# New instruction orders on four engines in a two-layer graph kernel, distance operands ahead of the gate roundings

## The chip, the cores and the metric

The kernel runs on the 8 cores of one Trainium2 chip. Each core works alone on 4 of the 32 graphs, with the same program; nothing is exchanged between cores. The metric is the device time in microseconds (us) of the slowest core.

## The reference, cut to what matters

```python
h = max(layernorm(x), 0)                       # (32 graphs, 256 nodes, 128 features)
# layer 0, added to x
xc     = h^T
c1     = relu(bn1(conv1 @ xc))
x_conv = relu(bn2(conv1d(c1, 17 taps)) + xc)^T
s      = h @ w_se.T + b_se                     # 3 numbers a node
A      = exp(-(|s_n|^2 + |s_m|^2 - 2 s_n.s_m)) * adj
x_nmp  = A @ relu(h @ w_msg.T + b_msg)
gi, gh = [x_conv, x_nmp] @ w_ih.T + b_ih,  h @ w_hh.T + b_hh
r, z   = sigmoid(gi_r + gh_r), sigmoid(gi_z + gh_z)
x      = x + (1 - z) * tanh(gi_n + r * gh_n) + z * h
# layer 1, added to x
h2  = max(layernorm(x), 0)
S   = (h2 @ W_a) @ (h2 @ W_a)^T, divided by its row norms on both sides
att = softmax(where(adj > 0, leaky(S, -0.2), -9e15))
x   = x + elu(att @ h2 + bias)
```

## The kernel before

A core takes its 4 graphs (numbered 0 to 3) as two pairs. All data of a core fits in SBUF, so nothing is tiled over time: each step of the reference is one small helper, called for a graph `b` or a pair `k`, and each engine has one list of such calls, written out by hand. An engine executes its list strictly in order. Every helper begins with waits on semaphores that the helpers it depends on have raised; so the order of each list, and nothing else, decides what a late operand holds up. Eight PSUM banks are shared by the products through tables (`BANK_...`); where a bank is used again, the PE list holds an extra wait for the reader of its old contents.

Products that need fp32 precision are made of reduced-precision (f32r) products of a rounded part and a rest: `x_hi` is the value rounded, `x_lo` what is left, and a product is hi*hi + hi*lo + lo*hi. So each weight and each operand needs a rounding (`..._rounded`, on ScalarE as an activation Copy or on VectorE as a cast) and a subtraction (`..._rest`, on VectorE).

The steps that the prediction speaks of:

- Start: `stats1`, `aggregates1`, `xn1_` (VectorE) and `rstd1_` (GpSimd) make the first layer norm. `hT_(b)` transposes it on TensorE, `h_cols(b)` copies it out with the relu (line 224 on ScalarE). `conv1(b)` (line 1105) follows, then `c1_cols(b)` (line 473) and `c1_hi(b)` (line 480) on ScalarE. `bias_high` and `bias_low` split the bias row for `messages(b)` (lines 1112 and 1115), whose columns `messages_out(b)` and `emb_(b)` (line 733) read.
- The 17-tap convolution works on even and odd columns with sums of neighbouring taps: `tap_sums`, `sums_rounded`, `sums_rest` for the shared sums (`c2_sh`, `c2_sl`), `even_...` and `odd_...` for single taps, `c1_d`, `d_hi`, `d_lo`, `c1_lo` for its input. Its products are `conv2_common`, `conv2_even`, `conv2_odd` (all line 1146), 26 products of 128x256 in each pair for each of the three terms. `common_` and `conv2_cols` take the result away.
- Distances: `emb_high`, `emb_low`, `square_high`, `square_low` (VectorE) fill the tile `lr`, `lrT_(k)` transposes it (line 1122), `dist_operands(k)` copies it into `dl` and `dr` with four ScalarE instructions (line 495), `dist(b)` is the product (line 1131), `exp_dist(b)` and `edge_product(b)` give `edge`, and `nmp(b)` (line 1139) multiplies it with the messages.
- Gates: `gate_rounded(part)` (line 221, tile `g_wh`) waits for the DMA of `g_w`, the 576 KB of gate weights; `gate_z_h`, `gate_r_c` and the like are products of three instructions each (lines 1086 to 1088); `update`, `reset`, `hn_`, `candidate_tanh` (ScalarE), `gated`, `candidate`, `keep_`, `new_state` (VectorE) finish the new state.
- Second layer and end: `stats2`, `xn2_`, `h2b_(b)` (line 858), `h2T_`, `h2_cols`, `xp`, `xp_cols`, `xp_scaled(3)` (line 865), `scores`, `row_norms`, `leaky`, `scaled` (line 870), `masked` (line 877), `prob_` (line 550), `probT_`, `probT_cols`, `pv`, `u_exp_`, `u_neg_`, `elu_`, `result`, and the store of each graph by SyncE.

All loads are issued in the first 8 us by SyncE and ScalarE and are not touched by the change.

Of the kernel before, what the change touches and what calls it, by code (L numbers as in the profile page):

```python
# [23 lines left out]
HH, HL, LH = range(3)  # L24
# [20 lines left out]
BANK_HT = (0, 1, 4, 2)  # L45
BANK_CONV1 = (0, 1, 4, 5)
BANK_MSG = (2, 3, 6, 2)
BANK_SIDES = (2, 0)
BANK_DIST = (2, 3, 5, 1)
BANK_NMP = (1, 5, 2, 4)  # L50
BANK_HN = (0, 5, 4, 6)
BANK_R = (5, 1, 6, 0)
BANK_ZI = (3, 2, 5, 2)
BANK_GRU = (0, 0, 6, 6)
BANK_H2T = (1, 3, 2, 4)
BANK_XP = (3, 5, 2, 4)
BANK_SCORE = (4, 5, 5, 2, 2, 6, 0, 4)
BANK_IMAG = (0, 0, 1, 2)
BANK_RROW = (0, 0, 0, 0)
BANK_PROB = (6, 4, 3, 2, 1, 6, 2, 0)  # L60
BANK_PV = (5, 6, 0, 4, 1, 6, 2, 1)
BANK_COMMON = (1, 6)
BANK_CONV2 = (0, 3)

def build(nc, x0, x1_in, x23, adj, adj_t, front, bias, w_a, att_in, w_taps0, w_taps1, w_taps2, w_taps3, w_gates, out):
# [6 lines left out]
    with ctx:  # L72
# [303 lines left out]
        def _(pool):  # L376
# [70 lines left out]

            identity()
            conv_pads()
            dist_constants()  # L450
            late_constants()
# [3 lines left out]
            rstd1_(2)  # L455
            rstd1_(3)
            gate_consts()
# [10 lines left out]
        def _(act):  # L468
# [104 lines left out]
            c1_hi(1)  # L573
            even_rounded(act, 0)
            d_hi(act, 0)
            even_rounded(act, 1)
            messages_out(act, 1)
            odd_rounded(act, 0)
            sums_rounded(act, 3)
            odd_rounded(act, 1)  # L580
            messages_out(act, 0)
            gate_rounded(act, 2)
            h_rounded(act, 1)
            gate_rounded(act, 0)
            dist_operands(0)
            gate_rounded(act, 1)
            exp_dist(0)
            exp_dist(1)
            h_rounded(act, 0)
            h_cols(act, 2)  # L590
            c1_cols(2)
            common_(0)
            n_rounded(act, 0)
            c1_hi(2)
            h_cols(act, 3)
            n_rounded(act, 1)
# [57 lines left out]
            prob_(2, 0)
            leaky(3, 1)
# [17 lines left out]
        def _(dve):  # L673
# [255 lines left out]
            stats1(2)
# [636 lines left out]
```

## Time and profile before

| | us |
|---|---|
| median of 3 runs | 74.79 (74.2 to 80.28) |
| the profiled execution, its device time | 73.74 |
| span of its slowest core (core 3), first to last instruction | 71.8 |
| spans of all eight cores | 70.9 to 71.8 |
| outside the span: 73.74 - 71.8 | 1.94 |

Busy time in that span: TensorE's products 65.2 us (91%), VectorE 58.8 (82%), ScalarE 45.8 (64%), GpSimd 15.5 (22%). All times in a timeline count from the start of the core's span. In a timeline row the first number is the start, the second the duration; neighbouring instructions overlap, so the next may start before the duration is over. A bracket at the end of a row gives the idle time of the engine ahead of it and what ended it. The rows themselves are in a section below.

### The profile page before, as it was taken

The page shows a single profiled execution, that of the slowest core. Times are in us where ns is not written, and L with a number is a line of the kernel's source. Part 1 is how long each engine was busy: PE and PEld are TensorE (multiplying, and loading weights), DVE is VectorE, ACT ScalarE, POOL GpSimd, SP SyncE. Part 2 cuts the span into 40 slices and gives each one's busy share as a digit, 9 for nine tenths or more (in the row PEclk, how much of TensorE's full clock was granted, in tenths as well). Part 3 has the DMA queues.
Part 4 walks back from the last instruction along what each step waited for, and adds up shares of the span by engine and source line. Part 5 has one row for each costly group of instructions (what it writes and reads, how often), then busy time and mean ns, then how long its engine had stood idle before and what let it go on. Part 6 is the DMA issues. An engine that isn't in the chain of part 4 may idle for free.

```text
span 71.8 us, 1649 instructions; the slowest of 8 cores (70.9 to 71.8 us)
## 1 busy us (share of the span) xinstructions
PE 65.2 (91%) x466; PEld 60.8 (85%) x466; DVE 58.8 (82%) x221; ACT 45.8 (64%) x130; POOL 15.5 (22%) x56
## 2 busy tenths in 40 slices
PE   4998979998899999999999999999999999789800
PEld 4996869997899999999999999989999779687600
DVE  0089899999599996978995748988789999999970
ACT  0992599539953807499422540266959789999940
POOL 5878000409400000000005000600342343300000
PEclk9999999999999999999999999999999999999998
DMA  0988999998200000000000000000000000002122
GB/s 4 210 174 234 331 319 278 295 333 325 78 8 0 0 5 0 9 0 0 0 0 0 0 0 0 9 0 0 0 0 5 0 0 9 0 0 73 61 73 85
DMA packets 2788, 5.24 MB, mean 73 GB/s; under 512 B 315, under 2 KB 1500, under 8 KB 2780
## 3 DMA queue, kind: packets, MB, share of 16 engines
q1 hardware_dynamic: 2592, 4.99, 23.7%
q10 hardware_dynamic: 188, 0.15, 0.6%
q8 instruction: 4, 0.07, 0.3%
q14 instruction: 4, 0.03, 0.1%
HBM read 4.61 MB, written 0.52 MB: 72 GB/s over the span
## 4 chain that ended last, share of the span: by engine, by line
PE 59%; DMA 15%; ACT 9%; SPq 5%; DVE 4%; issue 3%; DVEq 1%
PE bank L1146 16%; DMA g_w<-w_gates_dram 15%; PE bank L1086 6%; PE bank L1087 6%; PE bank L1088 6%; PE bank L1139 5%; PE bank L1297 4%; ACT edge L550 3%; PE bank L1293 3%; PE bank L1131 2%; ACT xn L556 2%; PE bank L1115 1%; PE bank L1105 1%; ACT raw L221 1%; ACT dr L495 1%
## 5 line engine op out<-in xcount | busy, mean ns | idle before, releaser
L393 POOL TENSOR_TENSOR var<-mv,eps 128x2 f32<-128x2 f32 x4 | 1.0, 239 | 27.9 <-DVE mv L844 27.9
L1092 PE MATMUL bank<-bias_ones 128*128 128x128 f32 x24 | 5.4, 416 | 1.0 <-DVE bias_ones L905 1.0
L1092 PEld LDWEIGHTS bank<-bias_ones 128*128 128x128 f32 x24 | 5.1, 321 | 1.0 <-DVE bias_ones L905 1.0
L1146 PE MATMUL bank<-cv_hi,c_wl 128*128 128x256 f32 x34 | 5.4, 285 | 0.0
L1146 PE MATMUL bank<-cv_lo,c_wh 128*128 128x256 f32 x34 | 5.3, 286 | 0.0
L1318 PE MATMUL bank<-r_t,raw 128*128 128x128 f32 x32 | 4.9, 287 | 0.1
L1146 PE MATMUL bank<-cv_hi,c_wh 128*128 128x256 f32 x34 | 4.9, 283 | 0.0
L399 POOL TENSOR_TENSOR imag<-mag,half 128x2 f32<-128x2 f32 x4 | 2.8, 689 | 9.3 <-ACT adjT L540 9.3
L1318 PEld LDWEIGHTS bank<-r_t,raw 128*128 128x128 f32 x32 | 4.1, 191 | 0.6 <-ACT raw L221 0.6
L1146 PEld LDWEIGHTS bank<-cv_hi,c_wl 128*128 128x128 f32 x34 | 4.6, 189 | 0.0
L1146 PEld LDWEIGHTS bank<-cv_lo,c_wh 128*128 128x128 f32 x34 | 4.6, 189 | 0.0
L1146 PEld LDWEIGHTS bank<-cv_hi,c_wh 128*128 128x128 f32 x34 | 4.5, 189 | 0.0
L1297 PE MATMUL bank<-z_t 128*128 128x256 f32 x16 | 4.4, 389 | 0.0
L550 ACT ACTIVATE edge<-edge,rmin 128x256 f32<-128x256 f32 x8 | 4.0, 506 | 0.5 <-DVE rmin L877 0.5
L1139 PE MATMUL bank<-edge,msg 128*128 128x256 f32 x16 | 4.0, 384 | 0.0
L525 ACT ACTIVATE z_t<-bank,gate_b 128x256 f32<-128x256 f32 x4 | 1.9, 473 | 3.2 <-PE bank L1088 3.2
L677 DVE BATCH_NORM_STATS2 stat<-x_in 128x6 f32<-128x128 f32 x8 | 1.9, 280 | 2.5 <-DMA x_in<-x_dram 2.5
L1086 PE MATMUL bank<-n_hi,g_wh 128*128 128x256 f32 x12 | 3.9, 328 | 0.0
L1086 PE MATMUL bank<-h_hi,g_wh 128*128 128x256 f32 x12 | 3.9, 326 | 0.0
L1146 PE MATMUL bank<-cv_hi,c_sh 128*128 128x256 f32 x18 | 3.5, 292 | 0.5 <-issue 0.5
L1146 PE MATMUL bank<-cv_lo,c_sh 128*128 128x256 f32 x18 | 3.7, 299 | 0.0
L1146 PE MATMUL bank<-cv_hi,c_sl 128*128 128x256 f32 x18 | 3.7, 294 | 0.0
(182 smaller groups left out, 229.4 us busy)
## 6 DMA issues: line engine op xcount, KB each, us to landing
adjT<-adj_t_dram SPq DMA_DIRECT2D x2, 512.0 KB, 10.1
adj_in<-adj_dram SPq DMA_DIRECT2D x2, 512.0 KB, 13.0
raw<-w_taps_dram SPq DMA_DIRECT2D x3, 256.0 KB, 6.9
g_w<-w_gates_dram SPq DMA_DIRECT2D x1, 576.0 KB, 10.7
out_dram<-msg SPq DMA_DIRECT2D x4, 128.0 KB, 1.8
raw<-w_taps_dram SPq DMA_DIRECT2D x1, 320.0 KB, 5.9
x_in<-x_dram SPq DMA_DIRECT2D x1, 256.0 KB, 7.8
fronts<-front_dram SPq DMA_DIRECT2D x1, 137.0 KB, 3.7
```

Of the source, the lines that this page charges most:

```text
L399: pool.tensor_tensor(imag[b][:, :], mag2[b][:, :], half[:, 0, :], ALU.pow).then_inc(imag_done, 1)
L525: act.activation(z_t[b][:, :], ps_cols(BANK_ZI[b]), ACT.Tanh, scale=0.5, bias=gate_b[:, 1:2]).then_inc(z_t_done, 1)
L550: act.activation(att[b][:, t, :], att[b][:, t, :], ACT.Exp, scale=-1.0, bias=rmin[b][:, t:t + 1], accum_out=rsum[b][:, t:t + 1]).then_inc( ...
L1086: pe.matmul(out, w_hi, v_hi, start=start, stop=False, skip_group_check=shared)
L1087: pe.matmul(out, w_hi, v_lo, start=False, stop=False, skip_group_check=shared)
L1088: return pe.matmul(out, w_lo, v_hi, start=False, stop=stop, skip_group_check=shared)
L1092: pe.matmul(bank[:, n, 0:P], bias_ones[:, :].bitcast(fp32), bias_ones[:, :].bitcast(fp32), start=True, stop=True)
L1139: last = pe.matmul(ps_cols(BANK_NMP[b]), msg[b][:, m, :], edge[b][:, m, :], start=(m == 0), stop=(m == NT - 1))
L1146: last = pe.matmul(out, (w_lo if term == LH else w_hi)[:, m, :], (v_lo if term == HL else v_hi)[:, :, of], start=(start and n == 0), stop= ...
L1293: pe.matmul(ps_cols(BANK_XP[b]), a_w[:, :], h2T[b][:, :], start=True, stop=True).then_inc(xp_steps[b], 1)
L1297: pe.matmul(ps_cols(BANK_SCORE[NT * b + t]), xpT[b][:, t * P:(t + 1) * P], xpT[b][:, :], start=True, stop=True).then_inc(score_mm, 1)
L1318: last = pe.matmul(bank[:, BANK_PV[NT * b + t], 0:D], probT[b][:, m, t * P:(t + 1) * P], h2b[b][:, m, :], start=(m == 0), stop=(m == NT - 1))
```

## The change

The same operations run, with the same shapes; the lists of calls of all engines but SyncE are written in new orders, and the tables of PSUM banks are new to fit. Eleven small operations go to another engine: `sums_rounded(1)`, `sums_rounded(2)`, `h_rounded(2)`, `h_rounded(3)`, `messages_out(2)`, `n_rounded(3)` and `c_rounded(1)` from VectorE to ScalarE, and `h_rounded(0)`, `h_cols(3)`, `c_rounded(2)` and `xp_cols(0)` from ScalarE to VectorE; one more pair is exchanged (`h2_cols(2)` to ScalarE, `h2_cols(3)` to VectorE). The diff, cut to the places that are spoken of below:

```diff
-BANK_HT = (0, 1, 4, 2)
-BANK_CONV1 = (0, 1, 4, 5)
-BANK_MSG = (2, 3, 6, 2)
+BANK_HT = (0, 0, 4, 4)
+BANK_CONV1 = (1, 0, 1, 4)
+BANK_MSG = (2, 1, 1, 6)
...
             c1_hi(1)
+            sums_rounded(act, 1)
+            even_rounded(act, 1)
+            d_hi(act, 0)
             even_rounded(act, 0)
-            d_hi(act, 0)
...
@@ vector
             stats1(1)
+            bias_high()
+            bias_low()
             aggregates1(1)
...
@@ tensor
             hT_(0)
             warm(1, 7)
+            pe.wait_ge(hT_done[0], 1)
+            hT_(1)
             conv1(0)
-            hT_(1)
+            conv1(1)
             messages(0)
-            conv1(1)
+            pe.wait_ge(c1_hi_done, 1)
             messages(1)
...
```

On TensorE the start of the list is this before (`hT` is the transposed first layer norm, `fronts` holds the weights of conv1 and of the messages):

```order
L1092 MATMUL bank<-bias_ones 128x128
L1105 MATMUL bank<-hT0,fronts 128x256
L1099 MATMUL bank<-ident,xn11 128x128 x2
L1112 MATMUL bank<-bias_parts,bias_ones 128x2x132
L1115 MATMUL bank<-fronts,hT0 128x131 x2
L1105 MATMUL bank<-hT1,fronts 128x256
L1112 MATMUL bank<-bias_parts,bias_ones 128x2x132
L1115 MATMUL bank<-fronts,hT1 128x131 x2
L1146 MATMUL bank<-cv_hi0,c2_sh 128x256 x5
```

and this now:

```order
L1092 MATMUL bank<-bias_ones 128x128
L1099 MATMUL bank<-ident,xn11 128x128 x2
L1105 MATMUL bank<-hT0,fronts 128x256
L1105 MATMUL bank<-hT1,fronts 128x256
L1112 MATMUL bank<-bias_parts,bias_ones 128x2x132
L1115 MATMUL bank<-fronts,hT0 128x131 x2
L1112 MATMUL bank<-bias_parts,bias_ones 128x2x132
L1115 MATMUL bank<-fronts,hT1 128x131 x2
L1146 MATMUL bank<-cv_hi0,c2_sl 128x256 x3
L1146 MATMUL bank<-cv_hi0,c2_sh 128x256 x5
```

The transpose of graph 1 (line 1099) stands ahead of the first convolution of graph 0 (line 1105), and both first convolutions ahead of both messages.

On ScalarE, behind the first `c1_hi(1)`, the list before reads (`g_wh` is the rounded gate weight, `dl` and `dr` are the distance operands):

```order
L221 ACTIVATE c2_wh<-raw 128x4x128
L221 ACTIVATE c2_sh<-c2_s 128x256
L221 ACTIVATE c2_wh<-raw 128x4x128
L224 ACTIVATE msg0<-bank 128x256
L221 ACTIVATE g_wh<-g_w 128x384
L221 ACTIVATE h_hi1<-hT1 128x256
L221 ACTIVATE g_wh<-g_w 128x384
L495 ACTIVATE dl0<-bank 16x2x128
L495 ACTIVATE dr0<-bank 16x2x128
L495 ACTIVATE dl0<-bank 16x2x128
L495 ACTIVATE dr0<-bank 16x2x128
L221 ACTIVATE g_wh<-g_w 128x384
```

and now:

```order
L221 ACTIVATE c2_wh<-raw 128x5x128
L221 ACTIVATE c2_wh<-raw 128x4x128 x2
L495 ACTIVATE dl0<-bank 16x2x128
L495 ACTIVATE dr0<-bank 16x2x128
L495 ACTIVATE dl0<-bank 16x2x128
L495 ACTIVATE dr0<-bank 16x2x128
L221 ACTIVATE c2_sh<-c2_s 128x256 x2
L221 ACTIVATE g_wh<-g_w 128x384 x2
L224 ACTIVATE msg0<-bank 128x256
L221 ACTIVATE g_wh<-g_w 128x384
```

The four copies of line 495 stood behind two gate roundings, and stand ahead of all three now. Two sum roundings (`c2_sh`) stand behind the four copies.

On VectorE, in the middle of the program where the second pair begins, the list before reads (`c_lo1` is the rest of graph 1's convolution output, `emb1` and `lr1` belong to the distances of the second pair, `c1_d1` to its convolution input):

```order
L733 COPY emb1<-bank 128x6
L749 CAST lr1<-emb1 128x4x6
L750 CAST lr1<-emb1 128x4x2x3
L751 TENSOR_TENSOR emb_sq1<-emb1 128x12
L225 TENSOR_SCALAR msg3<-bank 128x256
L225 TENSOR_SCALAR c_hi1<-c21 128x256
L790 SCALAR_TENSOR_TENSOR c_lo1<-c21,c_hi1 128x256
L240 TENSOR_TENSOR c1_d1<-c11 128x258
L241 TENSOR_TENSOR c1_d1<-c11 128x2x128
```

and now:

```order
L793 SCALAR_TENSOR_TENSOR c_lo1<-c21,c_hi1 128x256
L234 TENSOR_TENSOR cv_lo1<-c11,cv_hi1 128x2x128
L736 COPY emb1<-bank 128x6
L809 SCALAR_TENSOR_TENSOR gru0<-z_t0,hT0 128x256
L809 SCALAR_TENSOR_TENSOR gru1<-z_t1,hT1 128x256
L240 TENSOR_TENSOR c1_d1<-c11 128x258
L241 TENSOR_TENSOR c1_d1<-c11 128x2x128
L736 COPY emb1<-bank 128x6
L752 CAST lr1<-emb1 128x4x6
```

The two readings of the embeddings (`emb1`) stand behind the conv input's rest (`cv_lo1`), the two state shares and the differences (`c1_d1`). On TensorE their products, `messages(2)` and `messages(3)`, have gone back with them: from ahead of the gate products of graph 0 to behind all `z` and `in` gates of graphs 0 and 1, where `conv2_common(1, 1, HL)` and `gate_r_h(0)` stand ahead of them.

## Rows read from the trace of the kernel before

**Rows 1.** Spans and clock of single cores: core, span, mean granted clock.

```profile
core 2: 71.6 us, clock 1.000
core 3: 71.8 us, clock 0.995
```

**Rows 2.** Busy time by stretch of core 3, engine by engine, then PEclk, DMA share, GB/s.

```profile
10.20:18.20 8.00, 7.57 (x61) 7.36 (x61) 8.00 (x34) 6.11 (x16) 2.82 (x7) 1.00 0.95 298
18.20:30.00 11.80, 11.78 (x89) 11.43 (x90) 10.26 (x35) 6.47 (x16) 0.60 (x2) 1.00 0.04 12
30.00:45.00 15.00, 15.00 (x122) 14.80 (x121) 11.44 (x34) 7.50 (x17) 0.97 (x2) 1.00 0.00 0
45.00:60.00 15.00, 15.00 (x106) 13.55 (x105) 13.43 (x52) 10.87 (x38) 4.29 (x8) 1.00 0.01 3
60.00:71.80 11.80, 7.45 (x53) 6.08 (x51) 9.47 (x44) 8.83 (x35) 1.38 (x2) 0.97 0.13 44
```

**Rows 3.** Waits of TensorE on core 3: us in total, times, longest.

```profile
PE bank L1303 <- POOL imag L399: 0.7, 1, 0.7
PE bank L1146 <- issue: 0.5, 1, 0.5
PE bank L1131 <- ACT dr L495: 0.5, 1, 0.5
```

**Rows 4.** Timeline of TensorE, core 3, from conv1(0) to the first convolution products.

```profile
7.04 0.70 PE L1105 MATMUL bank<-hT,fronts 128*128 128x256 f32 x2 [0.25 <-ACT hT L224]
7.58 0.38 PE L1099 MATMUL bank<-ident,xn 128*128 128x128 f32 x2
...
10.18 0.84 PE L1146 MATMUL bank<-cv_hi,c_sh 128*128 128x256 f32 x5 [0.48 <-issue]
```

**Rows 5.** Timeline of ScalarE, core 3: first and last of the four conv1 readers.

```profile
8.28 0.56 ACT L473 ACTIVATE c<-bank,bn_b,bn_s 128x256 f32<-128x256 f32 x1
...
9.64 0.45 ACT L480 ACTIVATE cv_hi<-bank,bn_b,bn_s 128x128 fp32r<-128x128 f32 x1
```

**Rows 6.** Timeline of VectorE and of GpSimd, core 3: bias_high, and rstd1_(1).

```profile
4.98 0.22 DVE L714 CAST bias_parts<-bias_rows 33x132 fp32r<-33x132 f32 x1
...
5.28 0.19 POOL L381 TENSOR_TENSOR var<-mv,eps 128x2 f32<-128x2 f32 x1
```

**Rows 7.** The fourth load of taps: its issue, and issue to landing.

```profile
3.03 0.43 SPq L362 DMA_DIRECT2D raw<-w_taps_dram  x1
...
DMA to landing us min/median/max: 7.2/7.2/7.2
```

**Rows 8.** Timelines around the first distances, core 3: gate rounding, last copy, square_low.

```profile
15.49 0.52 ACT L221 ACTIVATE g_wh<-g_w 128x384 fp32r<-128x384 f32 x1 [1.85 <-DMA g_w<-w_gates_dram]
...
17.79 0.38 ACT L495 ACTIVATE dr<-bank 16x256 fp32r<-16x256 f32 x1
...
14.51 0.17 DVE L768 TENSOR_TENSOR lr<-emb_q,lr 128x8 f32<-128x8 f32 x1
```

**Rows 9.** The same rounding of tap sums on ScalarE and on VectorE, core 3.

```profile
12.44 0.41 ACT L221 ACTIVATE c_sh<-c_s 128x256 fp32r<-128x256 f32 x1
...
13.27 0.26 DVE L221 CAST c_sh<-c_s 128x256 fp32r<-128x256 f32 x1
```

**Rows 10.** Timeline of VectorE, core 3: emb_(3), and c1_d(1) behind a wait.

```profile
25.82 0.15 DVE L733 COPY emb<-bank 128x6 f32<-128x6 f32 x1
...
27.93 0.43 DVE L240 TENSOR_TENSOR c_d<-c 128x258 f32<-128x258 f32 x1 [0.59 <-ACT c L473]
```

**Rows 11.** Timelines of the end, core 3: xp_scaled(3), h2b_(3), masked(2, 0), prob_(2, 0).

```profile
59.91 0.42 DVE L865 TENSOR_TENSOR z_t<-bank,z_t 128x256 f32<-128x256 f32 x1
...
60.65 0.41 DVE L858 SCALAR_TENSOR_TENSOR r_t<-hn,att_b 128x256 f32<-128x256 f32 x1
...
62.61 0.41 DVE L877 CUSTOM_DVE_ANT_0 edge<-edge,adj_in 128x256 f32<-128x256 f32 x1
...
63.07 0.51 ACT L550 ACTIVATE edge<-edge,rmin 128x256 f32<-128x256 f32 x1
```

More of the change, by code:

```diff
@@ L1054, in _ @@
[L1054 removed]
             elu_(0, 1)
[L1056 removed]
+            scaled(3, 0)
             result(dve, 0, 1)
[L1058 removed]
+            masked(3, 0)
+            rinv_(2, 0)
             scaled(3, 1)
[L1060 removed]
             u_neg_(1, 0)
@@ L1351, in _ @@
-            dist(0)
-            dist(1)
-            hT_(2)
-            conv2_common(0, 3, HL)
+            conv2_common(0, 1, LH)
+            conv2_even(0, 1, HH, first=True)
+            conv2_even(0, 0, HH)
+            lrT_(0)
+            conv2_odd(0, 0, HH)
+            conv2_odd(0, 1, HL)
+            conv2_even(0, 1, HL)
+            conv2_odd(0, 0, HL)
+            conv2_odd(0, 1, HH)
+            conv2_common(0, 3, HL)
+            dist(0)
+            conv2_common(0, 2, HH)
+            conv2_odd(0, 1, LH)
@@ L1355, in _ @@
+            conv2_common(0, 1, HL)
+            conv2_common(0, 2, HL)
+            conv2_common(0, 2, LH)
+            conv2_odd(0, 0, LH)
+            pe.wait_ge(ed_done, 1)
+            hT_(2)
+            conv2_common(0, 3, HH)
+            conv2_common(0, 3, LH, last=True)
+            dist(1)
+            conv2_even(0, 0, HL)
             conv2_even(0, 0, LH)
-            conv2_common(0, 2, HL)
-            conv2_odd(0, 0, LH)
+            conv2_even(0, 1, LH, last=True)
+            pe.wait_ge(hT_done[2], 1)
@@ L1358, in _ @@
+            nmp(0)
+            pe.wait_ge(msg_done[1], 1)
             conv1(2)
-            conv2_common(0, 2, LH, last=True)
-            conv2_odd(0, 1, LH, last=True)
             gate_z_h(0)
+            nmp(1)
+            gate_in_n(0)
+            gate_z_n(0)
             hT_(3)
-            pe.wait_ge(common_done, 1)
-            nmp(0)
-            nmp(1)
-            messages(2)
-            messages(3)
-            gate_z_n(0)
-            gate_in_n(0)
             gate_z_c(0)
             gate_in_c(0, last=True)
+            conv1(3)
@@ L1435, in _ @@
[L1435 to L1445 removed]
+            conv2_common(1, 0, LH)
+            conv2_common(1, 0, HH)
+            conv2_common(1, 2, LH, last=True)
+            conv2_even(1, 1, HH)
+            conv2_odd(1, 0, LH, last=True)
```

485 lines of the change are left out of this document (228 added, 257 removed).

## The prediction

> **What bounds the kernel now.** I read the cores first: core 3 is the slowest with 71.8 us, and core 2 stands only 0.2 us behind it with 71.6 [rows 1]. A saving that only core 3 has is therefore worth at most those 0.2. Then the busy time by stretch [rows 2]: from 18.2 to 60 us TensorE is busy 41.78 of 41.80 us, at a full granted clock, while VectorE has 1.5, 3.6 and 1.6 us of idle time in the three stretches and ScalarE more. So for 42 us the program is TensorE's queue of products, and an order can gain there only if it lets the queue start earlier; an order that makes TensorE wait there loses. In 10.2 to 18.2 TensorE lacks 0.43 us, and in the last 11.8 us it is busy for 7.45 only. Third, the waits of TensorE [rows 3]: behind the start there are three of size, 0.5 ahead of the convolution (named "issue"), 0.5 ahead of the distances (released by the last copy of `dist_operands`), and 0.7 near the end behind `imag`. From the timelines I take what each waits for. The first product of the convolution starts at 10.18 [rows 4], just behind the end of `c1_hi(1)` at 9.64 + 0.45 = 10.09 [rows 5]: this is the true releaser behind the name "issue". The last copy for the distances ends at 17.79 + 0.38 = 18.17, and the gate rounding ahead of it had waited 1.85 us for the gate weights, up to 15.49, while the tile that it copies was complete at 14.51 + 0.17 = 14.68 [rows 8]. So a wait for weights that the distances don't need is passed on to them by ScalarE's order. After 60 the chain goes over VectorE and ScalarE: `xp_scaled(3)` at 59.91, the second `h2b` and the masks up to 62.61 + 0.41 = 63.02, and `prob_(2, 0)` at 63.07 [rows 11], then ScalarE nearly without a pause.
>
> **Start of the convolution: -0.28.** Before, `hT_(1)` starts at 7.58, behind `conv1(0)` at 7.04 [rows 4], and `h_cols(1)` on ScalarE depends on it; the first of the four readers of conv1 comes at 8.28 [rows 5]. Now `hT_(1)` can start at 7.04, 0.54 earlier, so ScalarE is free for the readers at 8.28 - 0.54 = 7.74. `conv1(0)` comes behind the transpose, which takes some 0.22 (two instructions of 128 columns, where the pitch of conv1(0) to the next is 7.58 - 7.04 = 0.54 for 256 columns): start 7.26, result at 7.26 + 0.70 = 7.96. The readers start at about 8.00 and keep their pitch of (9.64 - 8.28) / 3 = 0.45, so the last ends at 9.81, and the convolution starts at 9.90 instead of 10.18. `messages(1)` now stands behind `c1_hi(0)`, done at 8.00 + 2 x 0.45 = 8.9; its three products, some 0.6, fit in front of 9.9. On the other side, `bias_high` (0.22, [rows 6]) and `bias_low` now run ahead of `aggregates1(1)`, some 0.4 us in all. `rstd1_(1)` started at 5.28 right behind `rstd1_(0)` on GpSimd, and the statistics that it needs were ready before 4.98, when `bias_high` had its turn behind them [rows 6]; so 0.3 or more of this is covered, and if the bias row lands later than 4.98, when it was first read, the start loses up to 0.3. Bounds: +0.2 to -0.5; I take -0.28, as all its links have rows.
>
> **One new wait behind it: +0.1.** `even_rounded(1)` stands first of the tap roundings now and needs the fourth load of taps, which lands at 3.03 + 7.2 = 10.23 [rows 7]; with `d_hi(0)` behind it, the first even products can start at about 11.45, where TensorE would be at 11.5 having done the 13 common ones. `even_rounded(0)` follows, and its products wait some 0.1. Bounds 0 to +0.5, the upper one if the load lands 0.4 later.
>
> **Distances: -0.45 on core 3, nothing on the others.** The chain to `lr` is shorter by what has left it: `sums_rounded(1)` and `(2)`, both tap sums, `stats1(3)`, `d_lo(0)` and `even_rest(1)`. It ends near 12.6 instead of 14.68. `dist_operands(0)` runs from about 13.1 to 14.65, ahead of all gate roundings, and TensorE's list reaches `dist(0)` near 15.6. The wait of 0.5 goes, with 0.9 us to spare. What is late next: the two sum roundings behind the copies (done by 15.3; read at 15.9) and the gate roundings and `messages_out(0)`, which end at about 17.1, a microsecond ahead of where the last gate rounding could begin before (18.17), and hence delay nobody. Bounds 0 to -0.5.
>
> The sum roundings have gone to an engine that is slower at them: 0.41 us on ScalarE, 0.26 on VectorE for 128x256 [rows 9]. The Trainium skill (ScalarE: Activation LUTs, Rules for kernel authors) says to give simple elementwise work to VectorE and not to ScalarE, and the trace agrees with its direction. By that rule the change would lose 0.15 for each such move. By the rows it loses nothing up to 18 us, since ScalarE has 1.9 of 8.0 us idle there [rows 2].
>
> **The long middle, 18 to 60 us: 0.** The products are the same, so their 41.8 us stay, and what is gained ahead is kept if no product finds its operand late. I followed the new lists against the durations of the trace, wait by wait. The nearest operands are `n_lo_(2)` for `gate_in_n(2)` (ready at about the moment it is wanted), `xp_scaled(3)` for `scores(3, 0)` (0.1 ahead), `reset(0)` for `gate_hn(1)` (0.5 ahead) and `d_lo(1)` for `conv2_odd(1, 0, HL)` (1.2 ahead). None is late by more than 0.1. Bounds 0 to +2.6, for which see the third rival.
>
> **The end: -0.3.** `h2b_(3)`, 0.41 us long with a pitch of 0.33, stood between `xp_scaled(3)` and the masks [rows 11] and now stands ahead of `xp_scaled(3)`, partly in idle time; `masked(2, 0)` now comes ahead of `scaled(2, 1)`, which takes about 0.4, but behind `result(0, 0)`, about 0.2, so it ends 0.2 earlier. Together up to 0.5 on the way to `prob_(2, 0)`. But behind it ScalarE is busy without a pause (8.83 of 11.8 us in the last stretch, the rest being the store at the end), and the order of its last 20 calls hardly changes; what it doesn't get earlier it can't give back. Bounds +0.3 to -0.9; I take -0.3, nearer to nothing, as ScalarE's own work is the same.
>
> **The sum.** Core 3: -0.28 + 0.1 - 0.45 + 0 - 0.3 = -0.93, from 71.8 to 70.9. Core 2, without the wait of the distances: -0.48, from 71.6 to 71.1. Core 2 then is the slowest, and the span falls by 0.7. The profiled execution took 73.74, which becomes 73.0. It was faster than all three runs of the table (median 74.79, lowest 74.2), so against the median the same saving gives 74.1.
>
> **Rivals.** (1) *Nothing arrives.* ScalarE's last stretch sets the end, and the earlier queue of TensorE only makes it wait longer at the `imag` and `pv` waits [rows 3]. Then only what ScalarE gets earlier counts: 0 to 0.3 off, 74.6. For it: after 60 TensorE is idle for 4.35 us [rows 2]. Against it: up to 60 TensorE hasn't a gap, so everything behind comes earlier with it.
>
> (2) *More arrives.* With the queue 0.7 us earlier and both savings of the end kept (0.9), the span falls by 1.6 to 1.8: 73.1. For it: each link in the followed order was on time, and the follow-up of the lists gave an end even 1.5 earlier on core 3. Against it: rounding adds up over 200 products, and core 2 hasn't the third term.
>
> (3) *VectorE becomes the bound.* `messages(2)` and `messages(3)` were so early that `emb_(3)` ran at 25.82, ahead of `c1_d(1)` at 27.93 [rows 10]. Now `c1_lo(1)` waits for `c1_cols(3)` (about 26.5), and `emb_(2)` behind it waits for `messages(2)`, which on TensorE stands behind `gate_r_h(0)` and `conv2_common(1, 1, HL)`, at about 28.4. VectorE, in order, stands idle for about 1.0 and then 1.6 us, and both state shares, `c1_d(1)`, `emb_(3)`, `d_lo(1)` and all of graph 0's second layer queue behind. VectorE has 3.56 us idle in 30 to 45 [rows 2], so 2.6 more fit, barely. If they don't, TensorE waits. The point from which it decides is `d_lo(1)` ending behind TensorE's arrival at `conv2_odd(1, 0, HL)`, near 33.0, or `reset(0)` behind 32.0. The price is the whole 2.6 less 0.7 saved: 76.7; half of it gives 75.4. Against it: the spare 1.2 and 0.5 us there.
>
> **How the numbers follow.** The forecast (0.3 to 1.4 saved) has a chance of 0.5, nothing arrives 0.17, more arrives 0.2, VectorE the bound 0.13. About what a measurement of this kernel tells from no change is 2%, here 1.5 us. Faster by over 2% is the second rival and a tenth of the forecast's upper end: 0.25. Slower by over 2% is the third rival, in two thirds of its cases, and a late bias or tap load together with it: 0.12. The rest, 0.63, is within 2%. The range reaches from the second rival's time with its bounds, 72.7, to half of the third's, 75.4.
>
> **What would show each step.** In the changed profile: the first product of line 1146 near 9.9 and not 10.2; no wait of line 1131 on ScalarE; the copies of line 495 done by 14.8; TensorE without a gap from about 12 to 61; an idle time of VectorE ahead of `emb_(2)` of over 1 us, with no wait of TensorE within 5 us of it; `prob_(2, 0)` before 62.5. The prediction is wrong if TensorE's busy share between 20 and 60 falls under 99%, if the cores other than core 3 gain as much as core 3 through a term that I hold for core 3 alone, or if the last product comes earlier and the end doesn't.

## The result, and where the time went

The changed kernel takes 74.28 us (median of 20 runs, 73.83 to 75.64). The kernel before, run beside it, takes 73.75 us (median of 20, lowest 73.16). The ratio is 1.008 with a 95% interval of 1.006 to 1.0101: the change costs some 0.6 us, where I had forecast 0.7 us saved. In some executions one core or the cores of a die are slower at a lower granted clock (80.26 us in one of the kernel before, with cores 0 to 3 at 0.82 to 0.85), and the ratios leave these out. The profiled execution took 74.24 us with a span of 72.4 us. The cores of the changed kernel, beside [rows 1]:

```profile
core 2: 72.2 us, clock 0.999
core 3: 72.4 us, clock 1.000
core 4: 71.3 us, clock 0.997
```

The busy time by stretch of core 3, with the columns of [rows 2]:

```profile
10.20:18.20 8.00, 7.84 (x63) 7.65 (x64) 7.97 (x35) 7.18 (x16) 3.88 (x8) 1.00 0.95 295
18.20:30.00 11.80, 11.80 (x91) 11.48 (x91) 8.91 (x25) 6.46 (x16) 0.02 (x1) 1.00 0.06 19
30.00:45.00 15.00, 15.00 (x122) 14.75 (x121) 12.58 (x47) 7.90 (x18) 1.17 (x3) 1.00 0.00 0
45.00:60.00 15.00, 14.21 (x97) 12.97 (x97) 13.24 (x47) 10.56 (x36) 5.75 (x7) 1.00 0.01 2
```

The reader compares TensorE's first number with [rows 2]. In 10.2 to 18.2 it has won 0.27 us, from 7.57 to 7.84. From 18.2 to 45 it is still full. In 45 to 60 it was full and now lacks 0.79 us, and GpSimd is busy for 5.75 us there instead of 4.29. TensorE's waits on core 3, beside [rows 3], name where it stands idle:

```profile
PE bank L1303 <- POOL imag L399: 0.8, 2, 0.4
...
PE bank L1287 <- DVE z_t L221: 0.4, 1, 0.4
PE bank L1146 <- DVE c_sl L317: 0.4, 1, 0.4
```

The wait of line 1131 is gone, as forecast, and of the end's 0.7 us behind `imag` 0.4 are left; among the new waits are three of 0.4 us: at line 1287, at line 1146, and one of the two of line 1303. To see all cores at once I cut each core's timeline in three: from the start of `hT_(0)` to the first convolution product; from there to the start of the product that follows the last of a set that both orders have done by then (`scores(3, 1)` and `imag_row_(2)`); from there to VectorE's last instruction. Medians over the eight cores, in us:

| kernel | start | middle | end |
|---|---|---|---|
| before | 4.05 | 50.84 | 7.92 |
| changed | 3.89 | 52.00 | 7.58 |
| forecast for the changed one, core 3 | -0.28 | +0.1 - 0.45 + 0 | -0.3 |

So the start gained 0.16, the end 0.34, and the middle lost 1.16 us. The loss is two waits and some crumbs. The first wait, on the timelines of TensorE, VectorE and GpSimd, core 3 of the changed kernel:

```profile
45.05 1.49 POOL L395 TENSOR_TENSOR rstd<-var,half 128x2 f32<-128x2 f32 x1
...
44.98 0.68 DVE L780 TENSOR_SCALAR adj_in<-adj_in 128x1024 f32<-128x1024 f32 x1
45.57 0.42 DVE L861 SCALAR_TENSOR_TENSOR r_t<-hn,att_b 128x256 f32<-128x256 f32 x1
46.58 0.60 DVE L854 TENSOR_SCALAR hn<-x,mv,rstd 128x128 f32<-128x128 f32 x2 [0.58 <-POOL rstd L395]
47.09 0.29 DVE L225 TENSOR_SCALAR c_hi<-c 128x256 fp32r<-128x256 f32 x1
47.30 0.42 DVE L221 COPY z_t<-bank 128x256 f32<-128x256 f32 x1
...
47.77 0.44 PE L1287 MATMUL bank<-ident,hn 128*128 128x128 f32 x2 [0.41 <-DVE z_t L221]
```

Read from the bottom. `h2T_(1)` (line 1287) writes PSUM bank 4, which holds graph 0's result until `xp_cols(0)` (line 221 on VectorE, 47.30) has copied it out; that result had long been ready. It is queued behind `xn2_(1)` (line 854), which waited 0.58 us for `rstd2_(1)`, a power operation of 128x2 on GpSimd that took 1.49 us (it ends at 46.54, and `xn2_(1)` starts at 46.58, so the length isn't a flaw of the record). Six of the eight cores show this wait of 0.41 to 0.42; on cores 4 and 7 the operation took 1.16 us and the profile names none. In the kernel before `xp_cols(0)` was on ScalarE.

The second wait stands on all eight cores, 0.38 us each time:

```profile
55.84 1.42 POOL L399 TENSOR_TENSOR imag<-mag,half 128x2 f32<-128x2 f32 x1 [0.78 <-ACT adjT L540]
...
55.61 0.42 DVE L815 SCALAR_TENSOR_TENSOR nn<-z_t,nn 128x256 f32<-128x256 f32 x1
55.95 0.76 DVE L861 SCALAR_TENSOR_TENSOR r_t<-hn,att_b 128x256 f32<-128x256 f32 x2
...
57.40 0.40 PE L1303 MATMUL bank<-ident,imag 128*128 128x128 f32 x2 [0.38 <-POOL imag L399]
```

`imag_(1)` starts at 55.84 because its input `row_norms(1, 1)` stood behind `candidate_tanh(3)` on ScalarE, and takes 1.42 us. The same operation in the kernel before, on its core 3, with what VectorE runs beside it:

```profile
55.53 0.69 POOL L399 TENSOR_TENSOR imag<-mag,half 128x2 f32<-128x2 f32 x1 [1.38 <-ACT adjT L540]
...
55.33 0.48 DVE L870 SCALAR_TENSOR_TENSOR edge<-bank,imag,edge 128x256 f32<-128x256 f32 x1
55.72 0.42 DVE L877 CUSTOM_DVE_ANT_0 edge<-edge,adj_in 128x256 f32<-128x256 f32 x1
```

It takes 0.69 us there. The chain of waits of the changed kernel, 55 to 60 us, goes through it (start, us, what):

```profile
55.40 0.37 ACT adjT L540 x2
...
55.84 1.43 POOL imag L399
...
57.40 0.40 PE bank L1303 x2
```

So the length of GpSimd's operation goes with what VectorE runs beside it: 1.42 us beside `nn` and the two `h2b` (lines 815 and 861, all operands in SBUF), 0.69 beside a reader of PSUM (line 870) and the mask operation (line 877), which reads two SBUF tiles but starts 0.19 us behind the GpSimd operation. With 0.69 us it would have ended at 56.53, ahead of 57.02, when TensorE was free for the product. The last section works out from all traces what decides the length. The Trainium skill (GPSIMD Engine Reference, Specifications) says that the two engines share their way to SBUF and get in each other's way while VectorE runs an instruction with two SBUF inputs or in a two-port mode. The traces agree for the calls with two SBUF inputs, but only where the VectorE call started first (`nn` at 55.61, ahead of 55.84; line 877 at 55.72, behind 55.53). `pos_` has one SBUF input, and no row shows whether it runs in a two-port mode.

### The profile page after: what moved, and what is told of

Read it like the earlier page. It is cut to its first block, busy times and chain, and to the rows that moved or that the text cites. A ratio compares the mean times of both kernels' runs of the same rounds, so it can differ in the third digit from the quotient of the medians.

```text
span 72.4 us, 1646 instructions; the slowest of 8 cores (71.3 to 72.4 us)
## 1 busy us (share of the span) xinstructions
PE 65.0 (90%) x466; PEld 60.6 (84%) x466; DVE 58.0 (80%) x218; ACT 47.8 (66%) x133; POOL 17.8 (25%) x56
## 4 chain that ended last, share of the span: by engine, by line
PE 47%; DVE 22%; DMA 10%; ACT 6%; issue 5%; POOL 4%; SPq 2%; DVEq 0%
PE bank L1146 25%; DMA raw<-w_taps_dram 10%; PE bank L1086 3%; PE bank L1087 3%; PE bank L1088 3%; ACT adjT L540 3%; DVE xn L899 2%; PE bank L1139 2%; DVE edge L873 2%; POOL rstd L395 2%; POOL imag L399 2%; DVE edge L880 2%; PE bank L1131 1%; PE bank L1105 1%; ACT nn L530 1%
## 5 line engine op out<-in xcount | busy, mean ns | idle before, releaser
L1092 PE MATMUL bank<-bias_ones 128*128 128x128 f32 x24 | 4.9, 384 | 1.0 <-DVE bias_ones L908 1.0
L399 POOL TENSOR_TENSOR imag<-mag,half 128x2 f32<-128x2 f32 x4 | 3.6, 910 | 7.8 <-ACT adjT L540 7.8
L1092 PEld LDWEIGHTS bank<-bias_ones 128*128 128x128 f32 x24 | 4.6, 295 | 1.0 <-DVE bias_ones L908 1.0
L502 ACT ACTIVATE edge<-bank 128x512 f32<-128x512 f32 x4 | 2.4, 595 | 3.5 <-PE bank L1131 3.5
L1086 PE MATMUL bank<-h_hi,g_wh 128*128 128x256 f32 x12 | 4.4, 367 | 0.0
L873 DVE SCALAR_TENSOR_TENSOR edge<-bank,imag,edge 128x256 f32<-128x256 f32 x8 | 3.7, 478 | 0.2 <-PE bank L1303 0.2
L395 POOL TENSOR_TENSOR rstd<-var,half 128x2 f32<-128x2 f32 x4 | 3.8, 950 | 0.3
## 6 DMA issues: line engine op xcount, KB each, us to landing
adjT<-adj_t_dram SPq DMA_DIRECT2D x2, 512.0 KB, 10.2
```

The source lines that it names most:

```text
L395: pool.tensor_tensor(rstd2[b][:, :], var2[b][:, :], half[:, 0, :], ALU.pow).then_inc(rstd2_done, 1)
L399: pool.tensor_tensor(imag[b][:, :], mag2[b][:, :], half[:, 0, :], ALU.pow).then_inc(imag_done, 1)
L502: act.activation(edge[b][:, :, :], ps_tiles(BANK_DIST[b]), ACT.Exp, scale=2.0).then_inc(ed_done, 1)
L873: dve.scalar_tensor_tensor(att[b][:, t, :], ps_cols(BANK_IMAG[b]), imag[b][:, t:t + 1], att[b][:, t, :], ALU.mult, ALU.mult).then_inc(an_d ...
L1086: pe.matmul(out, w_hi, v_hi, start=start, stop=False, skip_group_check=shared)
L1092: pe.matmul(bank[:, n, 0:P], bias_ones[:, :].bitcast(fp32), bias_ones[:, :].bitcast(fp32), start=True, stop=True)
```

## Experiments on the two waits

**pos_(1) behind xn2_(1).** The order of VectorE in the changed kernel, edited:

```
-            pos_(1)
             h2b_(0)
             xn2_(1)
+            pos_(1)
```

> The changed kernel with pos_(1) moved on VectorE from ahead of h2b_(0) and xn2_(1) to behind xn2_(1). Theory (the wait of h2T_(1) comes from a slow power operation on GpSimd, and that is slow because VectorE runs instructions beside it): rstd2_(1), 1.49 us in the changed kernel where 0.69 is its shortest, falls to 1.1 or less, as only h2b_(0) is left beside it, and xn2_(1) starts near 46.2 instead of 46.6; but xp_cols(0) then waits behind pos_(1), so the wait of TensorE at L1287 stays at 0.2 to 0.5 and the time within 0.3 us of the changed kernel (ratio to before 1.005 to 1.011). Rival (the power operation is slow by itself, by its place or its data): it stays at 1.4 to 1.5, xn2_(1) starts as late as ever, and xp_cols(0) comes 0.6 later: the wait grows to 1.0.

74.99 us, ratio 1.0129 (1.006 to 1.0198), a little above the ratio that I expected, with an interval that holds the changed kernel's 1.008. GpSimd, VectorE and TensorE, core 3:

```profile
44.88 0.90 POOL L395 TENSOR_TENSOR rstd<-var,half 128x2 f32<-128x2 f32 x1
...
44.81 0.42 DVE L861 SCALAR_TENSOR_TENSOR r_t<-hn,att_b 128x256 f32<-128x256 f32 x1
...
47.61 0.44 PE L1287 MATMUL bank<-ident,hn 128*128 128x128 f32 x2 [0.42 <-DVE z_t L221]
```

The power operation takes 0.90 us on all eight cores, down from 1.49 on six and 1.16 on two, with nothing of GpSimd touched: what VectorE runs beside it changes its length. But the wait stayed, since `pos_(1)` then stood between `xn2_(1)` and `xp_cols(0)`. It is the queue ahead of `xp_cols(0)` that counts, not the operation by itself.

**xp_cols(0) ahead of xn2_(1).** Its source was long ready, so it need not stand behind a wait:

```
             h2b_(0)
+            xp_cols(dve, 0)
             xn2_(1)
             c_rounded(dve, 3)
-            xp_cols(dve, 0)
```

> The changed kernel with xp_cols(0) moved on VectorE ahead of xn2_(1), where VectorE stood idle for 0.58 us waiting for GpSimd. Theory (TensorE's wait of 0.41 at h2T_(1) is VectorE's order alone: xp_cols(0) queued behind an instruction that waits for GpSimd): the wait at L1287 goes to under 0.1, rstd2_(1) stays long (1.4 to 1.6), and the time falls by 0.3 to 0.4 us, ratio to before 1.003. Rival (xn2_(1) itself is what TensorE waits for): the wait stays at 0.3 or more, and the ratio at 1.008.

74.20 us, ratio 1.002 (0.9973 to 1.0066). GpSimd and TensorE, core 3:

```profile
44.66 1.50 POOL L395 TENSOR_TENSOR rstd<-var,half 128x2 f32<-128x2 f32 x1
...
46.95 0.41 PE L1287 MATMUL bank<-ident,hn 128*128 128x128 f32 x2
```

The operation is as slow as before the edit (1.50 us on six cores, 1.16 on two), and the wait is gone. The middle falls to 51.70.

**row_norms(1, 1) ahead of candidate_tanh(3)**, on ScalarE:

```
             row_norms(1, 0)
+            row_norms(1, 1)
             candidate_tanh(3)
-            row_norms(1, 1)
```

> The changed kernel with row_norms(1, 1) moved on ScalarE ahead of candidate_tanh(3). Theory (the wait of 0.38 at imag_row_(1) comes from the power operation starting late, at 55.84, and running 1.42 beside h2b_(1) and h2b_(2)): it starts near 55.1 and ends by 56.6, the wait of L1303 near 57 is gone, and the time falls by 0.3 to 0.4 us, ratio to before 1.003. Rival (the end is set by ScalarE's own work, whatever TensorE does at 57): the wait goes and the time stays, ratio 1.007 to 1.009.

74.17 us, ratio 1.0023 (0.9989 to 1.0058). GpSimd and TensorE, core 3:

```profile
54.70 0.69 POOL L399 TENSOR_TENSOR imag<-mag,half 128x2 f32<-128x2 f32 x1
...
56.47 0.38 PE L1303 MATMUL bank<-ident,imag 128*128 128x128 f32 x2
```

The operation starts 1.1 us earlier on the span's clock, ahead of `nn` and the two `h2b` (it now has `xn2` beside it), takes 0.69 us, and TensorE doesn't wait. The edit takes away the late start and the slowing together, and doesn't tell them apart. From `x1_base(3)` to `imag_row_(1)` TensorE needs 2.52 us instead of 3.05. The middle falls to 51.62.

**Both edits.**

> The changed kernel with both edits that took a wait away: xp_cols(0) ahead of xn2_(1) on VectorE, row_norms(1, 1) ahead of candidate_tanh(3) on ScalarE. Theory (the two waits of 0.41 and 0.38 us are the whole loss of the change, and add up): no wait of TensorE over 0.15 between 11 and 63 us, and the ratio to before is 0.997 (0.8 us under the changed kernel's 1.008). Rival (behind the waits the end is set by VectorE and ScalarE, which have their own work): the ratio stays at 1.001 to 1.003, as with either edit alone.

73.32 us, ratio 0.9944 (0.9915 to 0.9974). TensorE's stretches, core 3:

```profile
30.00:45.00 15.00, 15.00 (x124) 14.83 (x123) 12.40 (x45) 7.86 (x18) 0.97 (x2) 1.00 0.01 1
45.00:60.00 15.00, 15.00 (x106) 13.77 (x105) 14.07 (x50) 10.60 (x37) 5.07 (x8) 1.00 0.01 2
```

The hole of 0.79 us is closed. The middle is 50.98, start and end stay at 3.85 and 7.57. Two moved calls turn a loss of 0.8% into a gain of 0.56%, some 0.4 us, where I had forecast 0.7 for the change as it stood. The two single edits took 0.30 and 0.38 off the middle, together it is 1.02, more than the two waits of 0.41 and 0.38. The part of the middle ahead of `h2T_(0)`, which none of these edits touches, has medians from 31.73 to 32.01 us in these four kernels, so differences of the middle are no finer than 0.3; why it varies isn't shown.

**The power operation slowed in the kernel before.** VectorE's `pos_(1)` moved to where `rstd2_(1)` runs:

```
-            pos_(1)
             stats2(0)
...
             hb_sum(dve, 3)
+            pos_(1)
             c_lo_(2)
```

> The kernel before, with one call of VectorE moved: pos_(1) (128x1024, 0.7 us, from and to SBUF) from ahead of stats2(0) to behind hb_sum(3), which is beside the power operation of rstd2_(1) on GpSimd (0.86 us on all eight cores before). First theory (GpSimd's power operation is slowed by what VectorE runs beside it on SBUF tiles, and the slowing costs time only where a product waits behind it): the operation takes 1.2 to 1.5 us, xn2_(1) starts 0.3 to 0.6 us later, no wait of TensorE over 0.1 us appears, and the time stays within 0.3% of the kernel before. Rival (the power operation is slow in the changed kernel for another reason, such as its place behind other work of GpSimd): it stays at 0.86 us. Second rival (the slowing costs time wherever it falls): the time rises by 0.4 us or more.

74.31 us, ratio 1.0022 (0.9986 to 1.0057): no difference that the runs can show. GpSimd, VectorE and TensorE, core 3:

```profile
46.00 1.02 POOL L395 TENSOR_TENSOR rstd<-var,half 128x2 f32<-128x2 f32 x1
...
45.78 0.69 DVE L777 TENSOR_SCALAR adj_in<-adj_in 128x1024 f32<-128x1024 f32 x1
46.39 0.41 DVE L790 SCALAR_TENSOR_TENSOR c_lo<-c,c_hi 128x256 fp32r<-128x256 f32 x1
...
46.52 0.28 PE L1088 MATMUL bank<-n_hi,g_wl 128*128 128x256 f32 x1
46.85 0.38 PE L1086 MATMUL bank<-c_hi,g_wh 128*128 128x256 f32 x1
```

It went from 0.86 to 1.02 us on all eight cores, less than the 1.2 to 1.5 that I expected; the direction is right and the size isn't. `pos_(1)` ran beside only 0.47 us of it here (45.78 to 46.47), in the changed kernel beside 0.61, with `h2b_(0)` behind it. No product waited for `xn2_(1)`: the slowed operation itself held up nothing. But TensorE does wait, where I had expected no wait over 0.1 us: `pos_(1)` also stands ahead of `c_lo_(2)` now, which ends at 46.39 + 0.41 = 46.80, and the first product of the gates that read it starts at 46.85, 0.33 behind the one ahead (0.33 to 0.35 on all eight cores, where 0.12 is usual). From `h2T_(0)` to `h2T_(1)` TensorE needs 7.34 us (median) instead of 7.02. The interval of the time, -0.1 to +0.4 us, holds both this and nothing.

## Experiments on the other steps

**The distances, in the kernel before.** `dist_operands(0)` alone goes ahead of the three gate roundings:

```
             messages_out(act, 0)
+            dist_operands(0)
             gate_rounded(act, 2)
             h_rounded(act, 1)
             gate_rounded(act, 0)
-            dist_operands(0)
             gate_rounded(act, 1)
```

> The kernel before with one edit: dist_operands(0) on ScalarE ahead of all three gate roundings. Theory of the prediction (only a core where the gate weights land late had a wait of 0.45 ahead of the distances, and another core is almost as slow): no wait of line 1131 on any core, and the time is 0.0 to 0.2 us less, ratio 0.997 to 1.0. Rival (the gate roundings, now later by 1.5 us, make gate_rest and gate_z_h late): the ratio is over 1.002 and TensorE waits at line 1086.

74.56 us, ratio 1.0103 (1.0071 to 1.0134). ScalarE and TensorE, core 3:

```profile
16.12 0.37 ACT L495 ACTIVATE dl<-bank 16x256 fp32r<-16x256 f32 x1 [2.19 <-PE bank L1122]
...
20.52 0.39 ACT L224 ACTIVATE hT<-bank 128x256 f32<-128x256 f32 x1
...
20.96 0.70 PE L1105 MATMUL bank<-hT,fronts 128*128 128x256 f32 x2 [0.70 <-ACT hT L224]
```

The wait for the distances goes on every core, and all eight get one of 0.65 to 0.70 us at `conv1(2)`: ScalarE stands idle for 2.19 us for the tile, the gate roundings follow late, and `h_cols(2)` at 20.52 with them. By itself the move loses, as the rival had it, though TensorE's wait stands at line 1105 and not at 1086.

**The distances, in the new order.** From the version with both edits, `dist_operands(0)` goes behind two sum and two gate roundings again:

```
-            dist_operands(0)
             sums_rounded(act, 3)
             sums_rounded(act, 2)
             gate_rounded(act, 1)
             gate_rounded(act, 2)
+            dist_operands(0)
```

> From the version with both repairs (73.32 us), only dist_operands(0) on ScalarE goes back behind two sum roundings and two gate roundings, so that it waits for the gate weights and for some 1.5 us of rounding again. In that version the copies of line 495 end at 16.31 us on core 3 and dist(0) starts on TensorE at 17.23, 0.9 us later. First theory (the move is what keeps the distances from waiting, in this order of the rest): the copies end 1.5 us later, TensorE shows a wait of about 0.6 us at line 1131 or at the same place, on every core, and the time is 73.7 to 74.0. Rival (in the new order of TensorE the distances have enough room, and the move is worth nothing): no wait of 0.2 us or more at line 1131, and the time stays at 73.3.

75.00 us, ratio 1.0202 (1.0134 to 1.0271). TensorE, core 3:

```profile
17.24 0.50 PE L1131 MATMUL bank<-dr,dl 128*128 128x256 f32 x2 [1.32 <-ACT dr L495]
```

A wait of 1.23 to 1.39 us on all eight cores, twice what I expected; the middle rises from 50.98 to 52.80. In this order of TensorE, which reaches `dist(0)` earlier, the place of the copies is needed on every core, and not on core 3 alone.

**Messages early (the third rival).** From the version with both edits, `messages(2)` and `messages(3)` go up to behind `gate_in_c(1)`:

```
             gate_in_c(1)
+            pe.wait_ge(c1_hi_done, 3)
+            messages(2)
+            messages(3)
```

> The kernel of `both` with messages(2) and messages(3) moved on TensorE to behind gate_in_c(1), some 1.4 us earlier. Theory (the idle time of VectorE ahead of emb_(2), 1.62 us in the changed kernel, costs nothing, as TensorE has its operands up to 47 us): the idle time falls under 0.5 and the time is that of `both` within 0.1 us. Rival (third rival of the prediction: VectorE's backlog from there is what makes xp_cols(0) and graph 3's state late): the time falls by 0.3 to 0.8 us, and the small gaps of TensorE from 54 to 57 go.

73.59 us, ratio 0.9968 (0.9937 to 0.9998), no better than without. VectorE's idle time in the changed kernel, and then in this one, both core 3:

```profile
27.12 0.43 DVE L234 TENSOR_TENSOR cv_lo<-c,cv_hi 128x256 fp32r<-128x256 f32 x1 [1.04 <-ACT c L473]
29.16 0.16 DVE L736 COPY emb<-bank 128x6 f32<-128x6 f32 x1 [1.62 <-PE bank L1115]
```

```profile
28.25 0.17 DVE L736 COPY emb<-bank 128x6 f32<-128x6 f32 x1 [0.66 <-PE bank L1115]
29.69 0.42 DVE L809 SCALAR_TENSOR_TENSOR gru<-z_t,hT 128x256 f32<-128x256 f32 x1 [0.94 <-ACT z_t L525]
```

The two idle times that the rival named are there, 1.04 and 1.62 us. Taking the second down to 0.66 us only moves the idle time to a later call (0.94), and the middle is the same (51.00): it costs nothing. The first stays at 1.04 in this version and wasn't tried; TensorE has no gap behind it up to 45 us.

**The start.** Three other beginnings of TensorE. First, the HH products ahead of LH (changed kernel), then HH of both taps ahead of LH (both edits), then the old order of the transposes (both edits):

```
-            conv2_common(0, 0, LH, first=True)
-            conv2_common(0, 1, HH)
-            conv2_common(0, 0, HH)
+            conv2_common(0, 0, HH, first=True)
+            conv2_common(0, 0, LH)
+            conv2_common(0, 1, HH)
```

> The changed kernel with the convolution's first products in the order hi*hi of part 0, then lo*hi of part 0, then hi*hi of part 1. Theory (the first product waits for sums_rest(0) on the cores where the first taps land late, which took most of the 0.28 that the start was to give): no core shows a wait on VectorE's c_sl (0.2 to 0.45 on three cores of the changed kernel), the first product starts at 9.7 to 10.0 on all but the cores whose x arrives late, and the time falls by 0.1 to 0.3, ratio to before 1.004 to 1.007. Rival (the slowest cores are slow for another reason, late x): ratio 1.007 to 1.009.

```
-            conv2_common(0, 0, LH, first=True)
+            conv2_common(0, 0, HH, first=True)
             conv2_common(0, 1, HH)
-            conv2_common(0, 0, HH)
+            conv2_common(0, 0, LH)
```

> From the version with both repairs (73.32 us), TensorE's first common products go HH of tap 0, HH of tap 1, LH of tap 0, where they go LH of tap 0 first: the first product then needs only c1_hi and rounded taps, and the one that needs sums_rest(0) on VectorE comes third. If the wait for sums_rest(0) of 0.4 us on cores with late taps is what the start term lost: on such cores the first product starts 0.1 us behind c1_hi(1), no later gap over 0.1 us follows ahead of 12 us, and the time is 73.1 to 73.3. Rival (VectorE is late by itself there, so the wait moves to c1_lo(0) at the product HL of tap 0, as it did where HH, LH, HH stood first): a gap of 0.2 to 0.4 us ahead of that product, and 73.3 to 73.5.

```
+            conv1(0)
             pe.wait_ge(hT_done[0], 1)
             hT_(1)
-            conv1(0)
-            conv1(1)
             messages(0)
+            conv1(1)
```

> The kernel of `both` with TensorE's first calls in the order of before: conv1(0), hT_(1), messages(0), conv1(1), messages(1). Theory of the prediction (the earlier transpose brings the convolution 0.28 us earlier on every core): the first product of line 1146 comes 0.25 to 0.3 later than in `both`, and the ratio rises by 0.003 to 0.004. Rival (VectorE's sum roundings and rests, not c1_hi(1), now set the first product): it comes less than 0.15 later, on cores with late taps not at all, and the ratio rises by less than 0.002.

The first gives 75.23 us, ratio 1.0108 (1.004 to 1.0177), the second 73.84, ratio 0.9967 (0.9932 to 1.0002), the third 73.46, ratio 0.9949 (0.9921 to 0.9978). The reason for trying is this, in the changed kernel on core 3 (VectorE, then TensorE), and then the second of the three on core 1:

```profile
8.39 0.23 DVE L728 COPY c_s<-raw 128x128 f32<-128x128 f32 x1 [0.63 <-DMA raw<-w_taps_dram]
...
9.73 0.56 DVE L317 TENSOR_TENSOR c_sl<-c_s,c_sh 128x384 fp32r<-128x384 f32 x1
...
10.35 0.62 PE L1146 MATMUL bank<-cv_hi,c_sl 128*128 128x256 f32 x3 [0.39 <-DVE c_sl L317]
```

```profile
10.22 0.42 DVE L240 TENSOR_TENSOR c_d<-c 128x258 f32<-128x258 f32 x1
...
10.96 0.42 DVE L234 TENSOR_TENSOR cv_lo<-c,cv_hi 128x256 fp32r<-128x256 f32 x1
...
11.53 0.60 PE L1146 MATMUL bank<-cv_lo,c_sh 128*128 128x256 f32 x3 [0.53 <-DVE cv_lo L234]
```

Where the taps land late, the new first product, LH, waits for `sums_rest(0)`. With HH first it doesn't, but VectorE is late by itself there, and the wait comes back at `c1_lo(0)`, 0.18 to 0.37 us on four cores in the first version and 0.53 on one in the second. Neither ratio is below that of the version with both edits. The third puts the start back from 3.85 to 4.07: the order of the transposes is worth those 0.22 us, a little under the 0.25 to 0.3 that I expected. The time doesn't resolve them (0.9949 beside 0.9944).

**The end.** From the version with both edits, two places of VectorE as before the change:

```
-            h2b_(3)
             xp_scaled(3)
             rinv_(0, 1)
             rinv_(1, 0)
+            h2b_(3)
...
+            scaled(2, 1)
+            masked(2, 0)
+            masked(2, 1)
             result(dve, 0, 0)
-            masked(2, 0)
             rinv_(1, 1)
-            scaled(2, 1)
             u_neg_(0, 1)
-            masked(2, 1)
```

> From the version with both repairs (73.32 us; from its last common product to VectorE's last instruction 7.57 us, in the kernel before 7.92), only the end of VectorE's list goes back: h2b_(3) stands behind xp_scaled(3) and two rinv_ again, and scaled(2, 1), masked(2, 0), masked(2, 1) stand ahead of result(0, 0). First theory (these two places are the end term of the prediction): the stretch behind TensorE's last common product goes back from 7.57 to 7.8 to 8.0 us, prob_(2, 0) starts at least 0.2 us later, and the time is 73.5 to 73.8. Rival (ScalarE's unbroken run and its own new order give the 0.35 us, not these two places): the stretch stays within 0.05 us of 7.57 and the time at 73.3.

73.50 us, ratio 0.9988 (0.9951 to 1.0026). The end goes from 7.57 to 7.74: about half of the 0.35 us are these two places, less than the 7.8 to 8.0 that I expected. The other half was not looked for apart; the rest of the new order is what is left. The intervals of the two versions overlap a little.

## Why the prediction was wrong, step by step

**The failed step is "The long middle, 18 to 60 us: 0."** I had written that none of the operands is late by more than 0.1, and named `n_lo_(2)`, `xp_scaled(3)`, `reset(0)` and `d_lo(1)` as the nearest. None of these was late. Two that I hadn't named were: `xp_cols(0)` by 0.41 us on six cores and `imag_(1)` by 0.38 on eight. The step has no term for GpSimd and takes the durations of the trace of before as fixed. There `rstd2_(1)` took 0.86 us and `imag_(1)` 0.69; in the new order both start while VectorE runs a call that slows them (1.49 and 1.42 us), and two calls stand where the queue makes them late: `xp_cols(0)` behind `xn2_(1)`, which waits for the first operation, and `row_norms(1, 1)`, the input of the second, behind `candidate_tanh(3)`. The test that I gave, a busy share of TensorE under 99% between 20 and 60, came true: 40 - 0.79 of 40 us, 98%. The two waits are shown as the cause by the version with both edits, which has neither wait and the middle at 50.98 instead of 52.00. That a power operation's length hangs on VectorE's work is shown by `pos_(1)` moved both ways (1.49 to 0.90, 0.86 to 1.02). Which calls slow it, and by how much, is worked out in the last section.

**The start, -0.28: right in kind, -0.16 in size.** `c1_hi(1)` ended at 9.37 + 0.46 = 9.83 on core 3, where I had 9.81. But the first product is now LH, and on three cores (0, 3 and 5, whose taps land late) it waits for VectorE: on core 3 at 10.35 instead of 9.90. On the other five the start is 3.80 to 3.90 us, 0.15 to 0.25 under the 4.05 of before. I had taken ScalarE as its only releaser. The row of the first four readers was right, and the order within the convolution had changed with it.

**One new wait behind it, +0.1: not seen as a wait.** `even_rounded(1)` did wait for the fourth load of taps, 0.16 us, and no product behind it waited on core 3.

**Distances, -0.45 on core 3: the wait went, but the step's account was too small.** The copies ended at 14.92 + 0.38 = 15.30, not 14.65, and `dist(0)`, which came at 16.21, found them done. Nor was it core 3 alone that waited: in the kernel before, `dist(0)` on core 3 starts 0.86 us behind the product ahead of it, on cores 4, 5 and 7 0.42 to 0.47, just behind the last copy, and on the other four 0.24. The middle of before shows it: 50.70 to 50.72 us on those four cores, 50.97 to 51.03 on 4, 5 and 7, 51.43 on core 3. What I had as a gain of one core is, in the new order, a need of all cores (1.3 us without it), and in the old order a loss. A move's price belongs to the order in which it stands.

**The end, -0.3: right, -0.34.** My check `prob_(2, 0)` before 62.5 failed, at 63.60, as TensorE came later by the middle's loss; against TensorE's last common product the end is shorter.

**The third rival** was right on the mechanism and its place (VectorE idle for 1.04 and 1.62 us, no wait of TensorE within 5 us), and the price of the second idle time is nothing.

**What stays open.** The middle of the version with both edits is 50.98, with no wait for the distances on any core, and the four cores that didn't wait before have 50.71. Three groups of products are longer by about as much as these 0.27 us: on core 0 `x1_base(3)`, `centered_base(3)` and `x1_keep(3)` take 0.58, 0.55 and 0.52 us where they took 0.44, 0.45 and 0.44, 0.32 more together, and the other cores are within 0.01 of that. It is as though each found something late by a tenth; what that is isn't shown.

## What to carry to other kernels

When an order is followed or by a planner, give every operation of GpSimd two durations, its shortest and its longest in the trace (here 0.69 and 1.5 us), and see with the longer one which products come late; where the rule below holds, the length can be worked out from the list of VectorE. A call whose operand is long ready mustn't stand in an in-order queue behind one that waits for another engine; look for such pairs first, since putting two of them right took the ratio here from 1.008 to 0.9944. And an idle time of an engine, or a slowed operation, has a price only if one can name the product that waits behind it.

## What the runs showed of the hardware that I hadn't expected

One 128x2 power operation of GpSimd takes 0.69 us at its shortest and 0.86, 0.90, 0.94, 1.02, 1.16, 1.42, 1.49 or 1.50 elsewhere, up to 2.2 times as long, with operands of the same shape. The rows give a rule. What counts is a VectorE call that is already running when the operation starts, and that is either `pos_` or has two tile inputs, both in SBUF (`h2b_`, `nn`, `c_lo_`, the mask operation). The operation then ends 0.55 us behind the end of that call, and never takes less than 0.69:

| operation | VectorE call ends | operation ends | difference |
|---|---|---|---|
| `rstd2_(1)`, changed, core 3 | `h2b_(0)`, 45.57 + 0.42 = 45.99 | 45.05 + 1.49 = 46.54 | 0.55 |
| `imag_(1)`, changed, core 3 | two `h2b_`, 55.95 + 0.76 = 56.71 | 55.84 + 1.42 = 57.26 | 0.55 |
| `rstd2_(1)`, `pos_(1)` behind | `h2b_(0)`, 44.81 + 0.42 = 45.23 | 44.88 + 0.90 = 45.78 | 0.55 |
| `rstd2_(1)`, before with `pos_(1)` moved | `pos_(1)`, 45.78 + 0.69 = 46.47 | 46.00 + 1.02 = 47.02 | 0.55 |
| `rstd2_(1)`, before | `c_lo_(2)`, 45.76 + 0.43 = 46.19 | 45.87 + 0.86 = 46.73 | 0.54 |

The rows of the last line, core 3 of the kernel before:

```profile
45.87 0.86 POOL L395 TENSOR_TENSOR rstd<-var,half 128x2 f32<-128x2 f32 x1
...
45.76 0.43 DVE L790 SCALAR_TENSOR_TENSOR c_lo<-c,c_hi 128x256 fp32r<-128x256 f32 x1
```

A call of this kind that starts behind the operation leaves it at 0.69 (line 877 at 55.72 beside `imag_(1)` at 55.53, in the kernel before), and so does one with an input in PSUM (line 870, 57.29 to 58.14, beside `rstd2_(3)` at 57.73, same kernel). Where a second such call follows the first without a gap, it may or may not hold the operation up as well: with the same order, and VectorE's calls in the same place beside it to 0.02 us, `rstd2_(1)` takes 1.49 or 1.50 us on some cores and 1.16 on others. On core 4 of the changed kernel it took 1.16, 0.55 behind the end of `pos_(1)` and not of `h2b_(0)`:

```profile
44.45 1.16 POOL L395 TENSOR_TENSOR rstd<-var,half 128x2 f32<-128x2 f32 x1
...
44.38 0.68 DVE L780 TENSOR_SCALAR adj_in<-adj_in 128x1024 f32<-128x1024 f32 x1
```

In the fourteen traces there are 896 operations of the lines 395 and 399. In 382 no such call was running at the start, and each took 0.69. Of the other 514, 434 fit the rule within 0.03 us, with the first such call or, where another follows without a gap, with the one behind it; the remaining 80 all stand behind the mask operation of line 880 and end 0.63 to 0.65 behind it. The rule was read from these traces, and no run was made to test it.
